# Linear attention and mixture of experts on one core: two expert tiles inside the last attention chunk

## The chip, the cores and the metric

The kernel runs on one core of a Trainium2 chip. Its time is the device time of one execution in microseconds (us); a run is compared by the median of several executions. Profiled executions come with a trace, whose span is a little shorter than the device time of the same execution.

## The reference

The input is one sequence x of 2048 tokens, 128 wide. Two blocks follow each other, each with a residual and a layer norm without weights. The first is causal linear attention with 16 heads of 8, the second a mixture of 8 experts of which each token takes 2.

```python
q = elu(x @ Wq.T) + 1; k = elu(x @ Wk.T) + 1; v = x @ Wv.T      # 16 heads of 8
kv_cumsum = cumsum(k outer v, axis=tokens); k_cumsum = cumsum(k, axis=tokens)
out = einsum(q, kv_cumsum) / clip(einsum(q, k_cumsum), 1e-6)
x = layernorm(x + out @ Wo.T)
logits = (x * rsqrt(mean(x*x) + 1e-6) / sqrt(128) * router_scale) @ router_w
probs = softmax(logits); the two largest logits are taken, their probs renormalised
act = gelu(x @ gate0[e].T) * (x @ gate1[e].T)                  # 256 wide
x = layernorm(x + sum over the two experts of weight[e] * scale[e] * act @ linear[e])
```

## The kernel before, in words

The attention works on 16 chunks of 128 tokens, in 4 groups of 4. The expert part works on 39 tiles of 128 rows: each token's row is scattered twice into a DRAM buffer `zbuf`, once into each chosen expert's region, and tiles are read back from there, all rows of one tile belonging to one expert. The results are scattered into `both`, read back as `pl`, summed with the residual and normalised.

No scheduler is involved: each engine runs its own instruction list in the order in which the code writes it, and semaphores tie the lists together.

**Chunk loop.** `groups()` calls `step(g, m, route)` on each engine. In a step, TensorE projects chunk m+3 (`project`), forms the prefix sums of chunk m-1 (`prefix`, six matmuls), turns the attention output of chunk m-2 (`turn_o`), adds chunk m-1 to the running state (`state`), multiplies by that state (`inter`) and writes y of chunk m-2 (`put_out`). VectorE attends chunk m-1 (`attend`: three `prod`, one `num`, then `state_m`, the sum, `den`, `rden` and `o`). ScalarE makes the features' inputs and copies; GpSimd forms the outer products k x v (`outer`, 128x1152), square roots by a power (`roots`), and issues the row scatters (`scatter`, two DMAs per chunk).

**Routing**, per group of 4 chunks, is laid between the pieces of `attend` by `between(i)`: `choose` finds the two largest logits, `ranks` (TensorE) counts the rows of each expert, `weigh_and_place` gives weights and slots. In the kernel before, `choose(g-1)` lies in the step with route 0, `weigh_and_place(g-1)` in that with route 1. The last group has no such step behind it: its routing lies behind the attention and in the first tiles.

**Tile table.** `table(p, i)` (VectorE) decides, in three phases, which expert and which rows each tile takes: tiles 0 to 8 need groups 0 and 1 scattered, tiles 9 to 16 group 2, tiles 17 to 38 group 3.

**Tile loop.** Per tile: a fetch by SP, `turn_in` (transpose), `gates` (the two gate projections, 512 columns), gelu on ScalarE, `activate` on VectorE, `turn_act` (two transposes), `output` (two matmuls), `take` on VectorE (copy to SBUF) and `place` on GpSimd (the scatter into `both`). `tiles()` runs them with lags, so that iteration k holds `turn_in(k)`, `gates(k-1)`, `output(k-3)` and `turn_act(k-2)`. Before the loop and in its first iteration `keep_warm` issues matmuls on zeros.

Of the kernel before, what the change touches and what calls it, by code (L numbers as in the profile page):

```python
# [14 lines left out]
P = 128  # L15
# [26 lines left out]
PHASES = len(QUOTA) - 1  # L42
MOST = max(b - a for a, b in zip(QUOTA, QUOTA[1:]))
# [39 lines left out]
def build(nc, xT, wqkv, wo, rw, rscale, pes, gate_w, lin_w, consts, out):  # L83
# [4 lines left out]
    with ExitStack() as ctx:  # L88
# [107 lines left out]
        rank_ps = [B[7 if g == GROUPS - 1 else 0][:, 3 * D:3 * D + (GROUP + 1) * E] for g in range(GROUPS)]  # L196
        sum_ps = {g: B[i][:, 0:PAIR * D] for i, g in zip(SUM_BANKS, PE_PAIRS)}
        gate_ps, zinT_ps, actT_ps = B[0:2], B[2:4], B[4:6]
# [84 lines left out]
        dve_steps = sem("dve_steps")  # L283

# [41 lines left out]

        def yout_ps(k):

            return B[6 + (k % 2 if k >= QUOTA[-2] else 0)][:, 0:D]

        def tiles(eng, *stages, beside=lambda k: None):

            for k in range(TILES + max(lag for lag, _ in stages)):
                for lag, stage in stages:
                    if 0 <= k - lag < TILES:
                        stage(k - lag, (k - lag) % BUFS)
                beside(k)
# [4 lines left out]
        def _(sp):  # L342
# [44 lines left out]
            def fetch_phase(p):  # L387
                ahead = range(QUOTA[p], min(QUOTA[p] + 8, QUOTA[p + 1], BUFS if p < PHASES - 1 else TILES))
# [35 lines left out]
        def _(pool):  # L424
# [26 lines left out]
            def scatter(g, part=range(GROUP)):  # L451

                pool.wait_ge(route_done, g + 1)
                if is_last(g):
                    pool.wait_ge(v_z_done, GROUP // 2)
                    pool.wait_ge(z_done, CHUNKS - GROUP // 2)
                else:
                    pool.wait_ge(z_done, GROUP * (g + 1))
                for j in part:
                    for r in range(K):  # L460
                        pool.indirect_dma_start(  # L461
                            zbuf, bass.IndirectOffsetOnAxis(ap=slot[:, g, r, j:j + 1].bitcast(U32), axis=0),
                            rows[:, GROUP * g + j, r, :], None).then_inc(scattered[g], 16)

            def step(g, m, route):
                if exists(g, m + 2):
                    outer(g, m + 2)
                if route == 0:
                    roots(g - 1)
                if route == 0:  # L470
                    if g >= 2:
                        scatter(g - 2, (2,))
                if route == 1 and g >= 2:
                    scatter(g - 2, (3,))
                if route == 2:
                    scatter(g - 1, (0,))
                if route == 3:
                    scatter(g - 1, (1,))
# [3 lines left out]
            for g in range(GROUPS):  # L482
                for m in range(2, 6):
                    step(g, m, m - 2 if g else None)
            last = GROUPS - 1
            scatter(last - 1, (2,))
# [3 lines left out]
            scatter(last - 1, (3,))  # L490
            scatter(last)
# [9 lines left out]
            for k in range(TILES):  # L501
# [19 lines left out]
        def _(pe):  # L521
# [61 lines left out]
            def ranks(g):  # L583
# [8 lines left out]
                else:  # L592
                    pe.wait_ge(act_in, 3 * min(CHUNKS, GROUP * (g + 1) + GROUP + 3))
                to = rank_ps[g]
                pe.matmul(to, const("ones")[0:1, :],
                          base[0:1, :].unsqueeze(1).to_broadcast([1, GROUP + 1, E]), start=True, stop=False)
                n = GROUP * E
                pe.matmul(to[:, 0:n], stri_b[:, :], ind[:, :], start=False, stop=False)
                for by in range(1, GROUP + 1):
                    mm = pe.matmul(to[:, by * E:], ones_b[:, :], ind[:, 0:n + E - by * E], start=False,  # L600
                                   stop=by == GROUP)
                mm.then_inc(rank_done, 1)

            def clear_state():
                pe.matmul(state_ps, zero[:, 0:P], zero[:, :], start=True, stop=False, skip_group_check=True)\
                  .then_inc(state_zero, 1)

            def keep_warm(n, to=B[6]):
                for _ in range(n):
                    pe.matmul(to[:, 0:H * HE], zero[:, 0:P], zero[:, :], start=True, stop=True)  # L610

# [4 lines left out]
            def step(g, m, route):  # L616
# [17 lines left out]
                if route == 2:  # L634
                    if exists(g, m - 1):
                        prefix(g, m - 1)
                    pe.wait_ge(rank_used, g)
                    if exists(g, m + 3):
                        project(g, m + 3)
                else:  # L640
                    if exists(g, m + 3):
                        project(g, m + 3)
                    if exists(g, m - 1):
                        prefix(g, m - 1)
                if isinstance(g, int) and g == 0 and m == 2:
                    pe.wait_ge(fold_used, 2)
                if exists(g, m - 2):
                    turn_o(g, m - 2)
                if exists(g, m - 1):
                    state(g, m - 1)  # L650
                    inter(g, m - 1)
                if route == 1:
                    ranks(g - 1)
                if exists(g, m - 2):
# [5 lines left out]
            last = GROUPS - 1  # L660

            expert = [pe.alloc_register(f"expert{b}") for b in range(4)]

            def look_up(k):

                if k in QUOTA:
                    pe.wait_ge(table_done, QUOTA.index(k) + 1)
                pe.reg_load(expert[k % 4], tile_e[0:1, at(k)])

            def expert_of(k):  # L670
                return pe.snap(expert[k % 4], min_val=0, max_val=E - 1)

            def turn_in(k, b):
                pe.wait_ge(zin_loaded[b], 16 * (k // BUFS + 1))

                pe.transpose(zinT_ps[b % 2][:, 0:P], zin[:, b, 0:D], const("ident")).then_inc(zinTp_done, 1)  # L676

            def gates(k, b):
                e = expert_of(k)
                w = w_g[:, bass.ds(e, 1), :].rearrange("p e h -> p (e h)")  # L680
                pe.wait_ge(zinT_done, k + 1)
                after(pe, act_done, k - 1)

                pe.matmul(gate_ps[b % 2][:, :], zinT[:, b % 2, :], w, start=True, stop=True).then_inc(gate_done, 1)  # L684
                if k + 1 < TILES:
                    look_up(k + 1)

            def output(k, b):
                e = expert_of(k)
                pe.wait_ge(actT_done, k + 1)  # L690
                if k == QUOTA[-2]:
                    pe.wait_ge(rank_used, GROUPS)
                after(pe, yout_done, k if k <= QUOTA[-2] else k - 1)

                for h in range(HB):
                    mm = pe.matmul(yout_ps(k), actT[:, b % 2, h, :],  # L696
                                   w_l[:, bass.ds(e * (HB * D) + h * D, D)], start=(h == 0), stop=(h == HB - 1))
                mm.then_inc(yp_done, 1)

            def turn_act(k, b):  # L700
                pe.wait_ge(act_done, k + 1)

                for h in range(HB):
                    mm = pe.transpose(actT_ps[b % 2][:, h * P:(h + 1) * P], act[:, b % 2, h * P:(h + 1) * P],  # L704
                                      const("ident"))
                mm.then_inc(actTp_done, 1)

            def beside(k):
                if k == 0:
                    keep_warm(3)  # L710
# [580 lines left out]
```

## Time and profile before

| | us |
|---|---|
| median of 3 runs (185.61 to 186.28) | 186.26 |
| the profiled execution | 185.34 |
| its span | 183.5 |
| PE busy | 158.4 (86%) |
| VectorE (DVE) busy | 124.4 (68%) |
| GpSimd (POOL) busy | 121.7 (66%) |
| ScalarE (ACT) busy | 81.1 (44%) |

The span has three parts: chunks until about 92 us, tiles until about 162 us, and the sums with the second layer norm. The shares are means over parts with different limits, so each part is read by itself. PE is TensorE; SP issues the plain DMAs.

### The profile page before, as it was taken

The numbers are of one execution on the slowest core, as the hardware profiler recorded it, in microseconds if no ns is written. First come the engines' busy times: TensorE is split into PE (matmuls) and PEld (weight loads), VectorE is DVE, ScalarE is ACT, GpSimd is POOL, SyncE is SP. The second block draws the span as 40 slices with busy tenths as digits, with TensorE's granted clock in tenths as the row PEclk, the third lists the DMA queues.
The fourth block names the chain that finished last, engine by engine and source line by source line (L and its number), as shares of the span: only waits on it lengthen the run. The fifth ranks groups of instructions, "written<-read, shape, count | busy, mean of one in ns | idle before, by whom it ended". The sixth has DMA issues, their size and how long they took to land.

```text
span 183.5 us, 3375 instructions
## 1 busy us (share of the span) xinstructions
PE 158.4 (86%) x799; PEld 110.0 (60%) x799; DVE 124.4 (68%) x445; ACT 81.1 (44%) x294; POOL 121.7 (66%) x109
## 2 busy tenths in 40 slices
PE   7998999978997989479668999999999999889920
PEld 5765765644554656446544776677766777569610
DVE  0279999999999999999987674444344443402960
ACT  2444444445443532127226555565555655400560
POOL 7696555554889998880776777777778756640850
PEclk9999999999999699999999999999999999999996
DMA  4798000000010000011610544554433211117751
GB/s 121 189 416 352 0 5 2 0 0 0 15 33 16 29 29 31 31 44 42 152 44 29 119 123 134 167 132 117 116 98 105 76 40 36 43 43 256 233 162 38
DMA packets 16658, 16.59 MB, mean 90 GB/s; under 512 B 2704, under 2 KB 14480, under 8 KB 16512
## 3 DMA queue, kind: packets, MB, share of 16 engines
q1 hardware_dynamic: 13248, 10.64, 19.8%
q0 software_dynamic: 2304, 4.69, 7.6%
q10 hardware_dynamic: 1088, 1.05, 1.7%
q8 instruction: 8, 0.13, 0.3%
q14 instruction: 10, 0.08, 0.2%
HBM read 9.64 MB, written 6.73 MB: 89 GB/s over the span
## 4 chain that ended last, share of the span: by engine, by line
PE 41%; DVE 32%; issue 11%; DMA 5%; POOL 4%; ACT 2%; DVEq 1%; POOLq 0%; ACTq 0%; SPq 0%
PE bank L684 18%; DVE prod L937 11%; PE bank L696 10%; DVE num L944 7%; PE bank L704 5%; POOL zbuf L461 3%; DMA pl<-both 3%; PE bank L676 2%; DVE bank L955 2%; DVE qk L909 2%; PE bank L526 2%; DVE state_m L922 2%; DVE rden L961 2%; PE bank L610 2%; PE bank L732 1%
## 5 line engine op out<-in xcount | busy, mean ns | idle before, releaser
L497 POOL DMA_INDIRECT both<-yout,zin x39 | 37.3, 957 | 15.3 <-DVE yout L1177 8.9
L442 POOL TENSOR_TENSOR kv<-v,qk 128x1152 f32<-128x1152 f32 x16 | 34.9, 2180 | 16.3 <-DVE qk L909 16.2
L684 PE MATMUL bank<-w_g,zinT 128*128 x78 | 40.0, 595 | 0.6 <-ACT zinT L850 0.6
L461 POOL DMA_INDIRECT zbuf<-rows,slot x32 | 31.5, 983 | 13.6 <-issue 7.8
L696 PEld LDWEIGHTS bank<-w_l,actT 128*128 128x128 f32 x156 | 23.1, 190 | 19.7 <-issue 17.0
L541 PE MATMUL bank<-kv,C 128*128 128x432 f32 (+1 forms) x96 | 34.9, 501 | 0.0
L1177 DVE COPY yout<-bank 128x128 f32<-128x128 f32 x39 | 11.3, 291 | 33.1 <-PE bank L696 33.0
L541 PEld LDWEIGHTS bank<-kv,C 128*128 128x128 f32 x96 | 17.7, 198 | 13.4 <-issue 13.2
L696 PE MATMUL bank<-w_l,actT 128*128 x156 | 24.0, 276 | 1.1 <-ACT actT L860 1.1
L937 DVE TENSOR_TENSOR prod<-bank,qk 128x432 f32<-128x432 f32 (+1 forms) x48 | 23.7, 548 | 0.0
L855 ACT ACTIVATE gelu<-bank 128x256 f32<-128x256 f32 x39 | 15.0, 385 | 16.8 <-PE bank L684 16.8
L944 DVE TENSOR_REDUCE num<-prod 128x144 f32<-128x1152 f32 x16 | 21.6, 1353 | 0.5
L860 ACT COPY actT<-bank 128x256 f32<-128x256 f32 x39 | 14.5, 372 | 11.6 <-PE bank L704 11.6
L1170 DVE SCALAR_TENSOR_TENSOR act<-gelu,zin,bank 128x256 f32<-128x256 f32 x39 | 18.4, 472 | 1.1 <-ACT gelu L855 1.1
L759 ACT COPY oT<-bank 128x128 f32<-128x128 f32 x16 | 4.3, 270 | 27.2 <-PE bank L563 27.2
L526 PE MATMUL bank<-w_qkv,xTs 128*128 128x384 f32 x32 | 14.1, 523 | 1.4 <-ACT v L745 1.1
L610 PE MATMUL bank<-zero 128*128 128x144 f32 x90 | 14.3, 315 | 1.1 <-DVE zero L889 1.1
L704 PE MATMUL bank<-C,act 128*128 128x128 f32 x78 | 14.9, 273 | 0.0
L610 PEld LDWEIGHTS bank<-zero 128*128 128x128 f32 x90 | 13.6, 216 | 2.0 <-DVE zero L889 1.1
L909 DVE SCALAR_TENSOR_TENSOR qk<-eqk,rqk 128x256 f32<-128x256 f32 x16 | 8.7, 543 | 7.8 <-ACT rqk L742 7.8
L563 PE MATMUL bank<-C,o 128*128 128x128 f32 x16 | 5.0, 313 | 9.3 <-DVE o L965 9.0
L741 ACT ACTIVATE eqk<-bank 128x256 f32<-128x256 f32 x16 | 6.1, 380 | 13.9 <-PE bank L526 13.3
(123 smaller groups left out, 259.6 us busy)
## 6 DMA issues: line engine op xcount, KB each, us to landing
zin<-zbuf SPq DMA_DIRECT2D x39, 65.0 KB, 2.0
w_g<-in_gate_w SPq DMA_DIRECT2D x4, 512.0 KB, 8.0
w_l<-in_lin_w SPq DMA_DIRECT2D x1, 1024.0 KB, 10.6
pl<-both SPq DMA_DIRECT2D x4, 256.0 KB, 4.9
pl<-both ACTq DMA_DIRECT2D x4, 256.0 KB, 5.5
out<-pl SPq DMA_DIRECT2D x8, 128.0 KB, 1.8
both<-yout,zin POOLq DMA_INDIRECT x39, 2.3
zbuf<-pads SPq DMA_DIRECT2D x8, 65.0 KB
```

The source lines that it names most:

```text
L442: pool.tensor_tensor(kv[:, s, :].rearrange("p (h e d) -> p h e d", e=HE, d=HD), a, b, ALU.mult).then_inc(kv_done, 1)
L461: pool.indirect_dma_start(zbuf, bass.IndirectOffsetOnAxis(ap=slot[:, g, r, j:j + 1].bitcast(U32), axis=0), rows[:, GROUP * g + j, r, :], N ...
L497: pool.indirect_dma_start(both, bass.IndirectOffsetOnAxis(ap=zin[:, b, D + 1:D + 2].bitcast(U32), axis=0), yout[:, b, :], None).then_inc(p ...
L526: pe.matmul(qkv_ps[:, 0:3 * D], xTs[:, n, :], w_qkv[:, :], start=True, stop=True)\
L541: pe.matmul(pre_ps[b][:, 0:c1 - c0], const("tri"), kv[:, s, c0:c1], start=True, stop=True)\
L610: pe.matmul(to[:, 0:H * HE], zero[:, 0:P], zero[:, :], start=True, stop=True)
L684: pe.matmul(gate_ps[b % 2][:, :], zinT[:, b % 2, :], w, start=True, stop=True).then_inc(gate_done, 1)
L696: mm = pe.matmul(yout_ps(k), actT[:, b % 2, h, :], w_l[:, bass.ds(e * (HB * D) + h * D, D)], start=(h == 0), stop=(h == HB - 1))
L704: mm = pe.transpose(actT_ps[b % 2][:, h * P:(h + 1) * P], act[:, b % 2, h * P:(h + 1) * P], const("ident"))
L937: ve.tensor_tensor(prod[:, h0 * HE * HD:h1 * HE * HD].rearrange("p (h e d) -> p h e d", e=HE, d=HD), pre_ps[b][:, 0:cols].rearrange("p (h ...
L944: ve.tensor_reduce(num[:, :], prod[:, :].rearrange("p (c d) -> p c d", d=HD), AX.X, ALU.add).then_inc(summed, 1)
L1170: ve.scalar_tensor_tensor(out=act[:, b % 2, :], in0=gelu[:, b % 2, :], scalar=zin[:, b, D:D + 1], in1=gate_ps[b % 2][:, HID:2 * HID], op0= ...
```

## The change

1. The routing of groups 0 to 2 is moved one step ahead: `choose(g)` into the step that still writes y of the group's last chunk, `weigh_and_place(g)` into the step after it, and `table(0)` from the fourth step of group 2 to its second.
2. The tables count their own steps (`tb`, semaphore `table_steps`), so that table and routing instructions can be laid between each other.
3. The ranks of groups 0 to 2 are accumulated in the bank of the attention state (bank 5), in columns that one wider clearing matmul zeroes at the start; they lay in the projection's bank before, and the projection had to wait for their reading.
4. GpSimd's scatters move with the routing; the last outer product now stands behind all of group 1's scatters, and two placements stand before the last group's scatter.
5. `turn_in` of tiles 0 and 1 is done in the step of the last chunk's attention, `gates` of both and `turn_in(2)` in the step behind it. 9 pairs of filler matmuls (6 and 3) are dropped. The gelu table is loaded on ScalarE one step earlier.
6. The last group's routing lies between the steps of the first tiles; its ranks stand before `output(1)`.
7. `output` alternates between banks 7 and 6 from tile 0; it did so from tile 17 on.

```diff
-        rank_ps = [B[7 if g == GROUPS - 1 else 0][:, 3 * D:3 * D + (GROUP + 1) * E] for g in range(GROUPS)]
+        rank_ps = [B[5][:, H * HE + RANKS * g:H * HE + RANKS * (g + 1)] for g in range(GROUPS - 1)]
+        rank_ps.append(B[7][:, 3 * D:3 * D + RANKS])
+        cleared_ps = B[5][:, 0:2 * (H * HE)]
...
-            return B[6 + (k % 2 if k >= QUOTA[-2] else 0)][:, 0:D]
+            return B[7 - k % 2][:, 0:D]
...
+                if k == 1:
+                    pe.wait_ge(yout_done, 1)
+                    ranks(last)
                 pe.wait_ge(actT_done, k + 1)
-                if k == QUOTA[-2]:
+                if k == 0:
+                    pe.wait_ge(ssq_done, CHUNKS)
+                if k == 2:
                     pe.wait_ge(rank_used, GROUPS)
-                after(pe, yout_done, k if k <= QUOTA[-2] else k - 1)
+                after(pe, yout_done, k - 1)
...
+                if is_last(g) and m == GROUP:
+                    pe.wait_ge(rank_used, last)
+                    pe.wait_ge(act_in, 3 * CHUNKS)
+                    turn_in(0, 0)
+                if is_last(g) and m == GROUP + 1:
+                    gates(0, 0)
+                    gates(1, 1)
+                    turn_in(2, 2)
...
-                if is_last(g) and m < GROUP + 1:
-                    keep_warm(6 if m == GROUP else 4, B[1])
+                if is_last(g) and m < GROUP:
+                    keep_warm(4, B[1])
...
-            tiles(pe, (0, turn_in), (1, gates), (3, output), (2, turn_act), beside=beside)
+            tiles(pe, (0, EARLY + 1, turn_in), (1, EARLY, gates), (3, 0, output), (2, 0, turn_act))
...
             def step(g, m, route):
                 def between(i):
-                    if route is not None:
-                        parts[route](g - 1, i)
-                    if route == 3 and g == GROUPS // 2 and i >= 3:
+                    if m == GROUP + 1:
+                        choose(g, i)
+                    if route == 0:
+                        if i == 3:
+                            scale_gap(g - 1)
+                        weigh_and_place(g - 1, i)
+                    if route == 1 and g == GROUPS // 2 and i >= 3:
                         table(0, i - 3)
...
-            tiles(ve, (3, take), (1, activate), beside=beside)
+            tiles(ve, (1, EARLY, activate), (0, 0, beside), (3, 0, take))
```

TensorE, end of the chunk loop. In the kernel before, behind the last chunk's `prefix` (L541) come `turn_o` (L563), `state`, `inter`, `put_out` (L569, L570) and six filler pairs (L610), and then the last `turn_o`, `put_out` and tile 0 (`turn_in` L676, `gates` L684):

```order
L541 MATMUL bank<-kv,C 128x288
L563 MATMUL bank<-C,o 128x128
L548 MATMUL bank<-v,qk 128x144
L555 MATMUL bank<-state_m,qT 128x144
L569 MATMUL bank<-C,xTs 128x136
L570 MATMUL bank<-w_oc,oT 128x136
L610 MATMUL bank<-zero 128x144 x6
L563 MATMUL bank<-C,o 128x128
L569 MATMUL bank<-C,xTs 128x136
L570 MATMUL bank<-w_oc,oT 128x136
L668 TENSOR_LOAD tile_e
L676 MATMUL bank<-C,zin 128x128
```

In the changed kernel the same place reads (`turn_in` L641, `gates` L651, `turn_o` L574, `put_out` L580 and L581):

```order
L641 MATMUL bank<-C,zin 128x128
L574 MATMUL bank<-C,o 128x128
L566 MATMUL bank<-state_m,qT 128x144
L641 MATMUL bank<-C,zin 128x128
L580 MATMUL bank<-C,xTs 128x136
L581 MATMUL bank<-w_oc,oT 128x136
L629 TENSOR_LOAD tile_e
L651 ISA
L651 MATMUL bank<-w_g,zinT 128x512
L629 TENSOR_LOAD tile_e
```

The filler and the last `state` are gone; two transposes of tiles stand among the last chunk's work, and both `gates` stand ahead of the last `turn_o`.

GpSimd, from the third-last outer product (L442) on; L461 are row scatters, L448 roots, L489 the exponential, L497 placements. Before:

```order
L442 TENSOR_TENSOR kv<-v,qk 128x1152
L461 DMA zbuf<-rows,slot 18304x130 x2
L442 TENSOR_TENSOR kv<-v,qk 128x1152
L461 DMA zbuf<-rows,slot 18304x130 x2
L442 TENSOR_TENSOR kv<-v,qk 128x1152
L461 DMA zbuf<-rows,slot 18304x130 x2
L448 TENSOR_TENSOR root<-vare,C 128x8
L461 DMA zbuf<-rows,slot 18304x130 x10
L448 TENSOR_TENSOR root<-vare,C 128x8
L489 TENSOR_TENSOR r_elog<-C,r_dlog 128x4
L461 DMA zbuf<-rows,slot 18304x130 x10
L497 DMA both<-yout,zin 6016x128 x39
```

In the changed kernel (L450 outer product, L468 scatter, L456 roots, L499 exponential, L505 placement):

```order
L450 TENSOR_TENSOR kv<-v,qk 128x1152
L468 DMA zbuf<-rows,slot 18304x130 x4
L456 TENSOR_TENSOR root<-vare,C 128x8
L468 DMA zbuf<-rows,slot 18304x130 x4
L450 TENSOR_TENSOR kv<-v,qk 128x1152
L468 DMA zbuf<-rows,slot 18304x130 x8
L456 TENSOR_TENSOR root<-vare,C 128x8
L499 TENSOR_TENSOR r_elog<-C,r_dlog 128x4
L505 DMA both<-yout,zin 6016x128 x2
L468 DMA zbuf<-rows,slot 18304x130 x8
L505 DMA both<-yout,zin 6016x128 x37
```

Eight scatters and the roots of group 2 now stand between the last two outer products, eight scatters instead of ten before the last roots, and two placements ahead of the last eight scatters.

VectorE, the end of the last group's `choose`. Before, it runs to its end at L1030, and only then comes tile 0's `activate` (L1170):

```order
L986 TENSOR_REDUCE r_k<-r_key 128x4
L977 TENSOR_TENSOR ind<-C,r_k 128x32
L977 TENSOR_TENSOR r_gap<-r_m 128x4
L1026 TENSOR_TENSOR ind<-ind 128x32
L1030 TENSOR_TENSOR r_dlog<-r_gap,root 128x4
L1170 SCALAR_TENSOR_TENSOR act<-gelu,zin,bank 128x256
```

In the changed kernel tile 2's `activate` (L1154) stands in the middle of `choose`, with the table's last part (L1014 to L1144) behind it, and tile 0's `take` (L1161) behind the whole:

```order
L1154 SCALAR_TENSOR_TENSOR act<-gelu,zin,bank 128x256
L1043 SCALAR_TENSOR_TENSOR r_rest<-ind,y 128x32
L1014 TENSOR_REDUCE r_m<-r_rest 128x4
L1014 TENSOR_REDUCE tr_f<-pskip 1x8
L1009 TENSOR_SCALAR tile_e<-te_f 1x8
L1141 SCALAR_TENSOR_TENSOR done_rows<-taken,done_rows 128x8
L1144 SCALAR_TENSOR_TENSOR tile_r<-C,done_rows,tr_f 1x8
L1054 TENSOR_TENSOR ind<-ind 128x32
L1060 TENSOR_TENSOR r_dlog<-r_gap,root 128x4
L1161 COPY yout<-bank 128x128
```

So three tiles are activated before the last group's choice is complete, and the first `take` waits for that choice in VectorE's list.

## Rows read from the trace of the kernel before

**Rows 1.** Stretches: length, then busy us (instructions) per engine, granted clock, DMA

```profile
61.00:65.00 4.00, 4.00 (x15) 2.60 (x14) 3.93 (x15) 1.84 (x7) 3.81 (x3) 0.57 0.11 33
94.00:98.00 4.00, 2.16 (x12) 0.92 (x11) 2.32 (x12) 1.50 (x5) 3.45 (x4) 1.00 0.05 17
102.00:160.00 58.00, 57.45 (x318) 40.33 (x317) 26.90 (x90) 32.58 (x105) 41.70 (x44) 1.00 0.37 103
```

**Rows 2.** Chain that ended last, tile loop and its end: start us, us, what

```profile
105.42 0.86 PE bank L684 x2
...
157.56 0.86 PE bank L684 x2
...
162.41 2.25 DMA both<-yout,zin
```

**Rows 3.** Timeline, VectorE in the last chunks: start us, us, engine, line

```profile
65.69 1.48 DVE L937 TENSOR_TENSOR prod<-bank,qk 128x432 f32<-128x432 f32 x3
...
69.74 0.41 DVE L909 SCALAR_TENSOR_TENSOR qk<-eqk,rqk 128x256 f32<-128x256 f32 x1
...
70.07 1.48 DVE L937 TENSOR_TENSOR prod<-bank,qk 128x432 f32<-128x432 f32 x3
...
76.28 1.47 DVE L937 TENSOR_TENSOR prod<-bank,qk 128x432 f32<-128x432 f32 x3
...
81.95 1.49 DVE L937 TENSOR_TENSOR prod<-bank,qk 128x432 f32<-128x432 f32 x3
...
86.65 1.48 DVE L937 TENSOR_TENSOR prod<-bank,qk 128x432 f32<-128x432 f32 x3
...
90.45 0.29 DVE L965 TENSOR_TENSOR o<-bank,rden 128x128 f32<-128x128 f32 x1
```

**Rows 4.** Timeline, TensorE and ScalarE in the step before the last chunk

```profile
81.46 0.33 PE L563 MATMUL bank<-C,o 128*128 128x128 f32 x1 [1.08 <-DVE o L965]
...
82.41 1.69 ACT L783 ACTIVATE rows<-y,root 128x256 f32<-128x256 f32 x4
...
84.33 2.10 PE L541 MATMUL bank<-kv,C 128*128 128x432 f32 x6
...
84.54 1.28 ACT L817 ACT_TABLE_LOAD   x1
```

**Rows 5.** Timeline, first tiles: gates and gelu

```profile
93.56 1.02 PE L684 MATMUL bank<-w_g,zinT 128*128 x2
...
96.98 0.38 ACT L855 ACTIVATE gelu<-bank 128x256 f32<-128x256 f32 x1
97.21 1.12 PE L684 MATMUL bank<-w_g,zinT 128*128 x2 [0.58 <-ACT zinT L850]
...
103.63 1.02 PE L684 MATMUL bank<-w_g,zinT 128*128 x2
```

**Rows 6.** Timeline, VectorE behind the attention: table, then choice

```profile
90.66 0.16 DVE L1083 SCALAR_TENSOR_TENSOR nt_i<-base,C 128x8 int32<-128x8 f32 x1
...
93.01 0.21 DVE L1114 SCALAR_TENSOR_TENSOR tile_r<-C,done_rows,tr_f 1x8 int32<-1x8 f32 x1
...
93.15 0.17 DVE L986 TENSOR_REDUCE r_m<-y 128x4 f32<-128x32 f32 x1
...
95.60 0.19 DVE L1026 TENSOR_TENSOR ind<-ind 128x32 bf16<-128x32 f32 x1
```

**Rows 7.** Timeline of GpSimd: outer product, roots, last group's scatters

```profile
71.29 2.18 POOL L442 TENSOR_TENSOR kv<-v,qk 128x1152 f32<-128x1152 f32 x1
...
94.30 1.69 POOL L448 TENSOR_TENSOR root<-vare,C 128x8 f32<-128x8 f32 x1
...
100.96 0.96 POOL L461 DMA_INDIRECT zbuf<-rows,slot  x1 [1.14 <-DVE slot L1059]
...
109.80 0.96 POOL L461 DMA_INDIRECT zbuf<-rows,slot  x1 [0.30 <-issue]
```

**Rows 8.** DMA issues: median us from issue to landing at the end

```profile
zin<-zbuf SPq DMA_DIRECT2D x39, 65.0 KB, 2.0
```

More of the change, by code:

```diff
@@ L387, in fetch_phase @@
             def fetch_phase(p):
[L388 removed]
+                ahead = range(QUOTA[p], QUOTA[p] + (8 if p == 0 else 0))
                 sp.wait_ge(table_done, p + 1)
@@ L465, in step @@
             def step(g, m, route):
-                if exists(g, m + 2):
+                n = GROUP * g + m + 2
+                if n < CHUNKS - 1:
                     outer(g, m + 2)
[L468 to L478, printed above, removed]
+                if n == CHUNKS - 1:
+                    scatter(1, (1,))
+                if m == GROUP + 1 and not is_last(g):
+                    roots(g)
+                if g == 1 and 3 <= m < 5:
+                    scatter(0, (m - 3,))
+                if g == 2 and m < 4:
+                    scatter(0, (m,))
+                if g == 2 and m == 4:
+                    scatter(1, (0,))
+                if g == 2 and m == 5:
+                    scatter(1, (2, 3))
+                    outer(g, m + 2)
             for m in range(-2, 2):
@@ L483, in _ @@
                 for m in range(2, 6):
-                    step(g, m, m - 2 if g else None)
+                    step(g, m, None)
             last = GROUPS - 1
-            scatter(last - 1, (2,))
+            scatter(last - 1)
             roots(last)
@@ L499, in place @@
                     yout[:, b, :], None).then_inc(placed[b], 16)
-            for k in range(TILES):
+            for k in range(EARLY):
+                place(k)
+            scatter(last)
+            for k in range(EARLY, TILES):
                 place(k)
@@ new lines, in gates @@
+            def gates(k, b):
+                e = expert_of(k)
+                w = w_g[:, bass.ds(e, 1), :].rearrange("p e h -> p (e h)")
+                pe.wait_ge(zinT_done, max(k + 1, EARLY))
+                if k < EARLY:
+                    pe.wait_ge(qT_done, CHUNKS)
+                after(pe, act_done, k - 1)
+                pe.matmul(gate_ps[b % 2][:, :], zinT[:, b % 2, :], w, start=True, stop=True).then_inc(gate_done, 1)
+                if k + 1 < TILES:
+                    look_up(k + 1)
@@ L612, in _, with turn_act @@
+            def turn_act(k, b):
+                pe.wait_ge(act_done, k + 1)
+                for h in range(HB):
+                    mm = pe.transpose(actT_ps[b % 2][:, h * P:(h + 1) * P], act[:, b % 2, h * P:(h + 1) * P],
+                                      const("ident"))
+                mm.then_inc(actTp_done, 1)
             pe.wait_ge(zero_done, 1)
@@ L659, in _ @@
-            groups(pe, step)
[L660 to L676, printed above, removed]
@@ L700, in turn_act @@
[L700 to L710, printed above, removed]
-                if k == 1:
-                    ranks(last)
-            for i in range(GROUP):
-                pe.wait_ge(wg_loaded[i], 16)
+                if is_last(g) and m < GROUP:
+                    keep_warm(4, B[1])
@@ L1120, in _, with activate, take @@
-            parts = (choose, weigh_and_place, nothing, nothing)
+            last = GROUPS - 1
+            def activate(k, b):
+                ve.wait_ge(gelu_done, k + 1)
+                ve.scalar_tensor_tensor(out=act[:, b % 2, :], in0=gelu[:, b % 2, :], scalar=zin[:, b, D:D + 1],
+                                        in1=gate_ps[b % 2][:, HID:2 * HID], op0=ALU.mult, op1=ALU.mult)\
+                  .then_inc(act_done, 1)
+            def take(k, b):
+                ve.wait_ge(yp_done, k + 1)
+                ve.tensor_copy(yout[:, b, :], yout_ps(k)).then_inc(yout_done, 1)
@@ L1137, in step @@
                     if is_last(g):
-                        for i in range(6):
-                            table(1, i)
-                        choose(GROUPS - 1, 3)
-                        choose(GROUPS - 1, 4)
-                        choose(GROUPS - 1, 5)
+                        activate(0, 0)
+                        activate(1, 1)
+                        table(1, 0)
+                        table(1, 1)
+                        for i in range(3, 6):
+                            choose(last, i)
+                            table(1, i - 1)
```

286 lines of the change are left out of this document (147 added, 139 removed).

## The prediction, made before the changed kernel was run

> **What bounds the kernel now.** I read the table of stretches first. In the tile loop TensorE is busy 57.45 of 58.00 us at full granted clock, while VectorE has 26.90 and GpSimd 41.70 [rows 1]; from 94 to 98 us, where the first tiles should start, TensorE is busy only 2.16 of 4.00 [rows 1]. The chain that ended last says the same: from 105.42 to 157.56 it is nothing but TensorE's matmuls, 32 tiles at 1.63 us each, and it leaves the loop through the last placement at 162.41 [rows 2]. In the chunk loop VectorE sets the pace: its `prod` triples follow each other without a gap that another engine ends [rows 3].
>
> The change takes no TensorE work from a tile, so the loop keeps its 1.63 us and everything behind the last placement keeps its length. What the change can give is read at one place: how much sooner the loop reaches its steady pace. Before, the gates of tile 5 begin at 103.63 [rows 5], and from there each tile costs 1.63. I work out when they begin now.
>
> **Chunk loop: nothing.** Ahead of the last chunk's attention the same instructions lie between VectorE's attention pieces as before: three choices, three weighings, one table. Only their steps change. Before, the last three steps took 6.21 (table), 5.67 (choice) and 4.70 (weighing), and a plain one 4.38, which holds the feature instruction of 0.41 that the last steps lack [rows 3]. Now the last three are choice, weighing and a plain one of 4.38 - 0.41 = 4.0. The sum up to the last chunk is unchanged, so its attention would still start at 86.65; the two before it start at 82.65 and 77.95, about 0.7 to 1.7 later than theirs did.
>
> **The last chunk's start: 0.2 us lost.** The short last step leaves TensorE less room. Its list from `turn_o` to the end of the next `prefix` took 81.46 to 86.43, 4.97 us, with ranks and filler in it [rows 4]. Now `o` of chunk 13 is ready at 82.6, and `inter` behind it needs a copy on ScalarE that stands behind two normalisations (four took 1.69) and the table load of 1.28, which has moved one step ahead [rows 4]. The gap's scaling is done at about 80.9 (77.95 plus `prod` and `num`), exponential and normalisations to 82.2, load to 83.5, copy, `inter` at 83.8, then `put_out` and the four filler pairs, and the six matmuls of 2.10 from 85.7 to 87.8. VectorE's first `prod` is just in time, its third ends at 88.3 instead of 88.1. So `o` of chunk 15 ends at about 90.9, against 90.45 + 0.29 = 90.74 [rows 3].
>
> **Tiles 0 and 1: most of the gain.** The two transposes fit behind `prefix` (87.7 to 88.7). Gates 0 start at about 89.4 and gates 1 at 90.3, against 93.56 and 97.21 [rows 5]. The price is put on the last chunk: two gelus of 0.38 [rows 5] and a copy stand on ScalarE ahead of its `oT`, so the last `put_out` starts at about 92.0 and y is there at 93.0. The dropped nine filler pairs are covered by this work. Gates 2 follow at 92.8; `output(0)` waits for ScalarE's variances and copy until 94.0; gates 3 start at 94.8.
>
> **What is late next.** Output 1 now has the last group's ranks ahead of it, and these wait for tile 0's `take`, which stands behind the whole last choice on VectorE. Queued behind this wait on TensorE are `turn_act(2)`, `turn_in(5)` and gates 4, on which all later tiles hang. Alone, the table took 90.66 to 93.22 and the choice 93.15 to 95.79 [rows 6]. Now two of the table's six parts lie before y is ready; the choice (2.64), the rest of the table (about 1.75), one `activate` (0.47), gap scaling and `take` (0.5) follow from 93.0. Laid end to end they need 5.3 us, to 98.3. Woven they need less, since the choice is a chain of 13 dependent instructions of some 0.2 each, with room between them: in the attention a choice added only 5.67 - 4.00 = 1.67 us instead of 2.64 [rows 3, 6]. I take 4.5 us: `take` ends at 97.5. Then ranks (0.5), output 1 at 98.1, gates 4 at 98.8, gates 5 at 100.5. The other wait, the last roots, does not bind: eight scatters from 84.3 put the roots at 94.2 to 95.9, as before (94.30 + 1.69) [rows 7]; ScalarE's normalisation waits there, but tile 4's transposed input is copied by 96.6, 2.2 us before its gates.
>
> 103.63 - 100.5 = 3.1 us gained [rows 5].
>
> **GpSimd and SP, cost nothing with this cover.** The last outer product (2.18 [rows 7]) now ends at about 84.2, behind group 1's scatters and the roots of group 2; TensorE wants it at 85.7, so 1.5 us of cover. The last group's scatters start at about 102.1, not 100.96, as its slots come at 100.6 and `place(1)` stands ahead; one takes (109.80 - 100.96) / 7 = 1.26 [rows 7], so the eight are issued by 111.9 and 37 placements, 1.26 each, could start their last at 157.7. The loop hands over its last tile at 162.41 - 3.1 = 159.3 [rows 2], later, so GpSimd is not the bound; cover 1.6. Tile 17 needs all scatters landed plus a fetch of 2.0 [rows 8]: about 117 against a transpose due at 118.1; cover 1.
>
> **Costed at nothing:** the wider clearing matmul (144 more columns at the start, while VectorE waits for features); the ranks' new bank and the projection's dropped wait (the projection ran ahead of VectorE); the second output bank (the loop has the same 1.63 on both sides of tile 17 [rows 2]); SP's row look-ups, which now precede each fetch of the second and third phase, since those fetches follow placements at 1.26 apiece.
>
> **Sum.** 185.34 for the profiled execution, less 3.1, is 182.2. That execution lies 0.9 below the median shown, 186.26; against the median I forecast 183.2. Bounds: no weaving gain on VectorE 2.3 us; a weaving as good as in the attention, with `output(0)` and not the take as the next limit, 4.2 us: 184.0 to 182.0.
>
> **The clock, weighed.** The change drops filler from a stretch in which TensorE already idles. The trace of before shows 94 to 98 us at 2.16 of 4.00 busy and a granted clock of 1.00, and 61 to 65 us at 0.57 although the engine was busy throughout [rows 1]; the first row speaks against a fall at the loop's start, and the new stretch is about as busy as the old one. The Trainium skill (TensorE: Matmul & The Clock Gate, Part 1) says that the throttled clock is the default and activity releases it; by that rule filler is what the loop's opening lives on, and dropping it invites the lower of the two levels, 1.2 GHz. No row here shows such a fall at that place. By the row the sum stays at 183.2; by the rule it is the last rival's.
>
> **Rivals.**
> - *Fetch or placement late* (gain 1 to 2.3; 185.3 to 184.0). Placement and scatter landings have covers of 1.0 to 1.6 us. If the last slots come 2 us later, the eight scatters, tile 17 and all placements shift, and the gain shrinks by what exceeds the cover. For it: GpSimd has 41.70 busy of 58 in the loop [rows 1], so a late start is made up by only 1.63 - 1.26 = 0.37 a tile. Against: 39 tiles make up 14 us.
> - *No difference* (186.3). The last roots stand behind eight scatters, and scale, weights and normalisation behind the roots. If the outer product and scatters are each held 4.3 us longer than I found (1.2 of cover on the scaling, then 3.1), the early tiles stall for the same thing as before and the gain is gone. That is three and a half scatters; nothing in GpSimd's rows makes it wait that long.
> - *Slower, by the clock* (186.3 plus 1.6 per tile). At half clock a tile of 1.63 us takes up to 3.27. A fall at the loop's opening decides against the change once it lasts two tiles (2 x 1.63 = 3.3 us lost); four tiles give 189.7. A stretch like 61 to 65 would cost about 4 x 0.43 = 1.7 and leave a gain.
>
> **How the numbers follow.** Forecast (1.9 to 4.3 gained) 0.65; late fetch or placement 0.14; no difference 0.12; slower 0.09. Faster by over 0.5% (0.9 us, about what a measurement of this kernel tells from no change) 0.79; within 0.12; slower 0.09. For 8 in 10 the range takes the forecast, the late fetch and a little beyond: 181.9 to 185.5.
>
> **What would show it.** Right: attention of the last chunk starts near 86.7; gates 0 and 1 near 89.4 and 90.3; tile 0's `take` near 97.5, followed at once by ranks; gates 5 near 100.5 and 1.63 a tile from there, no stall at tile 17; placements waiting for `yout` at the end. Wrong: a `prefix` waiting for GpSimd; TensorE idle until after 98.5 at output 1; a gap ahead of tile 17's transpose; placements still back to back at the end; a granted clock under 1.00 in the first tiles; a last stage of another length.

## The result, and the profile after

The changed kernel takes 185.08 us (median; 184.34 to 187.53), the kernel before 186.90 beside it (185.61 to 187.99). The ratio is 0.9932, 95% interval 0.9908 to 0.9955: 1.3 us faster (0.8 to 1.7), inside the range of 181.9 to 185.5, but less than half of the 3.1 us that the forecast was made of. The ratio is taken over undisturbed executions, so it need not be that of the medians. The profiled execution took 184.98, span 183.1.

The gates on TensorE show how much of the gain arrived (timeline of the changed kernel: start us, us, engine, line, operation; the first row is gates 0 and 1 together, the others gates 2 to 5):

```profile
91.20 1.98 PE L651 MATMUL bank<-w_g,zinT 128*128 x4 [0.53 <-issue]
94.88 1.02 PE L651 MATMUL bank<-w_g,zinT 128*128 x2
96.89 1.02 PE L651 MATMUL bank<-w_g,zinT 128*128 x2
100.62 1.02 PE L651 MATMUL bank<-w_g,zinT 128*128 x2
102.26 1.02 PE L651 MATMUL bank<-w_g,zinT 128*128 x2
```

Gates 5 begin at 102.26 against 103.63 [rows 5]: 1.37 us gained, not 3.1. The five starts lie 1.8, 2.1, 2.1, 1.8 and 1.8 us behind the forecast's 89.4, 92.8, 94.8, 98.8 and 100.5. The distances among them are within 0.4 us of the forecast, so the new weave of the tile steps does about what was worked out, and the delay is older than the first gate. The stretches of [rows 1] (same columns) show no fall of the clock at the loop's opening, where filler was dropped:

```profile
94.00:98.00 4.00, 3.79 (x18) 2.14 (x18) 3.79 (x28) 2.52 (x12) 2.63 (x2) 1.00 0.10 33
104.00:160.00 56.00, 55.02 (x302) 38.30 (x300) 25.40 (x87) 30.81 (x99) 41.13 (x43) 1.00 0.35 100
```

**The first loss** is on VectorE, in the attention of chunk 13, which carries group 2's weighing. Its timeline (rows answering [rows 3]; `prod` opens chunks 13, 14 and 15) and GpSimd's beside it (answering [rows 7]):

```profile
77.31 1.48 DVE L965 TENSOR_TENSOR prod<-bank,qk 128x432 f32<-128x432 f32 x3
80.72 2.95 DVE L1005 TENSOR_TENSOR pe<-pes_b,ind 128x64 f32<-128x64 f32 x1
84.86 1.47 DVE L965 TENSOR_TENSOR prod<-bank,qk 128x432 f32<-128x432 f32 x3
88.89 1.48 DVE L965 TENSOR_TENSOR prod<-bank,qk 128x432 f32<-128x432 f32 x3
```

```profile
80.40 0.96 POOL L468 DMA_INDIRECT zbuf<-rows,slot  x1 [0.31 <-issue]
81.38 2.19 POOL L450 TENSOR_TENSOR kv<-v,qk 128x1152 f32<-128x1152 f32 x1
```

The product `pe`, 128x64, takes 2.95 us. The view of this tile has its four executions (ns, shortest/median/longest):

```profile
L1005 DVE TENSOR_TENSOR pe<-pes_b,ind x4: 215/215/2947, 39.8 to 100.6; 128x64 f32<-128x64 f32 x4
```

The long one ends at 83.67, as GpSimd's last outer product ends (81.38 + 2.19 = 83.57). So the step from chunk 13 to 14 takes 7.55 us where 4.70 was forecast, and the last attention starts at 88.89 instead of 86.65: 2.24 us late and not 2.85, since chunk 13 starts at 77.31, 0.64 ahead of the forecast's 77.95. The view of the chain that ended last has all 2.95 us in it.

**The second loss** lies at tile 17. The chain around it (start us, us, what), then TensorE's gates of tile 15, tile 17's transpose and the gates behind it:

```profile
113.03 5.16 DMA zbuf<-rows,slot
...
118.27 0.31 SPq L376
...
118.81 1.84 DMA zin<-zbuf
```

```profile
118.58 1.02 PE L651 MATMUL bank<-w_g,zinT 128*128 x2
120.70 0.33 PE L641 MATMUL bank<-C,zin 128*128 128x128 f32 x1 [0.43 <-DMA zin<-zbuf]
120.99 1.12 PE L651 MATMUL bank<-w_g,zinT 128*128 x2
122.72 0.59 PE L651 MATMUL bank<-w_g,zinT 128*128 x1
```

The last group's last scatter is issued at 113.03 and lands 5.16 us later; tile 17's fetch follows it, and two sets of gates are 2.41 and 1.73 us apart instead of 1.63: 0.88 us lost. SyncE's timeline shows a large neighbour, the 455 KB of padding rows issued 0.44 us ahead of that scatter:

```profile
112.59 0.43 SPq L393 DMA_DIRECT2D zbuf<-pads  x1
```

The end of the loop has the form that was forecast: the last placements wait for VectorE's `yout`, and the last is issued at 161.91, against 162.41 [rows 2]: 1.37 - 0.88 = 0.49 sooner.

```profile
161.91 0.96 POOL L505 DMA_INDIRECT both<-yout,zin  x1 [0.37 <-DVE yout L1161]
```

The two profiled executions differ by 185.34 - 184.98 = 0.36 us, not by the 1.3 of the ratio: the trace of the kernel before is of an execution shorter than all 20 beside the changed kernel (185.61 at the least). So the traces place the two losses, but the rest of the measured gain is in no trace.

### The profile page after: what moved, and what is told of

It is laid out like the page before. It is cut to its first block, busy times and chain, and to the rows that moved or that the text cites. A ratio compares the mean times of both kernels' runs of the same rounds, so it can differ in the third digit from the quotient of the medians.

```text
span 183.1 us, 3336 instructions
## 1 busy us (share of the span) xinstructions
PE 153.9 (84%) x779; PEld 105.7 (58%) x779; DVE 126.4 (69%) x445; ACT 81.2 (44%) x294; POOL 122.0 (67%) x109
## 4 chain that ended last, share of the span: by engine, by line
DVE 36%; PE 29%; issue 12%; DMA 11%; POOL 6%; ACT 1%; SPq 1%; ACTq 1%; DVEq 1%; POOLq 0%
PE bank L651 12%; DVE prod L965 11%; PE bank L668 6%; DVE num L972 6%; POOL zbuf L468 4%; DMA pl<-both 4%; PE bank L676 3%; DMA zbuf<-rows,slot 3%; DMA xTs<-in_xT 2%; DVE bank L983 2%; DVE pe L1005 2%; DVE qk L937 2%; PE bank L641 2%; DVE state_m L950 2%; DVE rden L989 2%
## 5 line engine op out<-in xcount | busy, mean ns | idle before, releaser
L505 POOL DMA_INDIRECT both<-yout,zin x39 | 37.5, 961 | 15.0 <-DVE yout L1161 7.8
L450 POOL TENSOR_TENSOR kv<-v,qk 128x1152 f32<-128x1152 f32 x16 | 34.9, 2180 | 17.2 <-DVE qk L937 17.1
L651 PE MATMUL bank<-w_g,zinT 128*128 x78 | 40.0, 596 | 0.5 <-issue 0.5
L1154 DVE SCALAR_TENSOR_TENSOR act<-gelu,zin,bank 128x256 f32<-128x256 f32 x39 | 18.7, 479 | 30.6 <-ACT gelu L843 30.6
L468 POOL DMA_INDIRECT zbuf<-rows,slot x32 | 31.5, 985 | 10.3 <-issue 8.2
L552 PE MATMUL bank<-kv,C 128*128 128x432 f32 (+1 forms) x96 | 33.7, 487 | 0.0
L552 PEld LDWEIGHTS bank<-kv,C 128*128 128x128 f32 x96 | 17.0, 190 | 13.2 <-issue 12.7
L574 PE MATMUL bank<-C,o 128*128 128x128 f32 x16 | 5.0, 314 | 13.1 <-DVE o L993 13.1
L676 PE MATMUL bank<-C,act 128*128 128x128 f32 x78 | 14.9, 273 | 0.0
L937 DVE SCALAR_TENSOR_TENSOR qk<-eqk,rqk 128x256 f32<-128x256 f32 x16 | 9.2, 574 | 7.1 <-ACT rqk L759 7.1
L574 PEld LDWEIGHTS bank<-C,o 128*128 128x128 f32 x16 | 2.2, 139 | 18.9 <-DVE o L993 18.7
L651 PEld LDWEIGHTS bank<-w_g,zinT 128*128 128x128 f32 x78 | 11.8, 191 | 1.4 <-issue 1.1
L1161 DVE COPY yout<-bank 128x128 f32<-128x128 f32 x39 | 11.0, 283 | 2.0 <-PE bank L668 2.0
L620 PE MATMUL bank<-zero 128*128 128x144 f32 x72 | 10.9, 306 | 1.1 <-DVE zero L917 1.1
```

Source lines behind the costliest of these rows:

```text
L450: pool.tensor_tensor(kv[:, s, :].rearrange("p (h e d) -> p h e d", e=HE, d=HD), a, b, ALU.mult).then_inc(kv_done, 1)
L468: pool.indirect_dma_start(zbuf, bass.IndirectOffsetOnAxis(ap=slot[:, g, r, j:j + 1].bitcast(U32), axis=0), rows[:, GROUP * g + j, r, :], N ...
L505: pool.indirect_dma_start(both, bass.IndirectOffsetOnAxis(ap=zin[:, b, D + 1:D + 2].bitcast(U32), axis=0), yout[:, b, :], None).then_inc(p ...
L552: pe.matmul(pre_ps[b][:, 0:c1 - c0], const("tri"), kv[:, s, c0:c1], start=True, stop=True)\
L1154: ve.scalar_tensor_tensor(out=act[:, b % 2, :], in0=gelu[:, b % 2, :], scalar=zin[:, b, D:D + 1], in1=gate_ps[b % 2][:, HID:2 * HID], op0= ...
```

## The experiments

Theory: a VectorE product that reads both operands from SBUF stands still while GpSimd multiplies an outer product; the change moved the last outer product behind group 1's scatters, where it meets such a product. Rivals: ScalarE's table load (81.53 to 82.83, moved into this step too) or the matmuls hold VectorE; or moving the product back only hands the delay to the scatters. For tile 17: the large padding transfer slows the last scatter, or the scatter is slow of itself.

Kernels 1 to 4 ran together, with the kernel before at 186.82 us beside them; 5 to 8 together, with it at 186.80. All times are medians, ratios are to the kernel before.

**1. The outer product ahead of the scatters again.**

```diff
-                if n < CHUNKS - 1:
+                if n < CHUNKS:
                     outer(g, m + 2)
...
                     scatter(1, (2, 3))
-                    outer(g, m + 2)
```

> Only change: GpSimd multiplies chunk 15's outer product ahead of group 1's scatters (where the kernel before had it), no longer behind them. Theory A (a VectorE product whose two operands both lie in SBUF stands still until GpSimd's running outer product ends, so pe12's 2.95 us in the third weighing is that outer product's): pe12 back to 0.2-0.25 us, the attention step of chunk 13 about 4.9 us instead of 7.55, chunk 15's first product at about 86.7 instead of 88.89, tile 5's gates at about 100.3 instead of 102.26; the kernel 1.5 to 2.0 us under the changed kernel, with tile 17 still late by about 0.8. Rival B (the hold comes from something else in that stretch: ScalarE's table load at 81.53-82.83, or the matmuls beside it): pe12 stays near 2.9 us and the time within 0.4 us of the changed kernel. Rival C (the step gets its 2 us back, but group 1's scatters, now 2.2 us later, hand tile 0's rows to the fetch later, and the last chunk waits for them): gates of tile 5 no earlier than 101.5, gain under 0.8 us.

Measured: 182.96 us, ratio 0.9803 (0.9762 to 0.9844). `pe` took 0.21 us again. The profiled execution itself was one of the longest (184.28): TensorE's granted clock fell just in the third weighing, 0.73 over 73 to 82 us, so its steps can't be read, and kernel 8 looks again.

```profile
73.00:82.00 9.00, 7.03 (x33) 5.52 (x32) 8.69 (x37) 3.09 (x15) 7.70 (x7) 0.73 0.11 34
```

**2. GpSimd's order as changed, but no product with two SBUF operands in that weighing.** `pes_ps` and `w12_ps` are free columns of bank 6.

```diff
+                if psum and i == 5:
+                    copy(pes_ps, pes_b[:, :], last=1)
-                if i == 4:
-                    tt(pe12[:, :, :, :], pes_b[:, :]...
+                if i == (5 if psum else 4):
+                    tt(pe12[:, :, :, :], pe_in...
...
-                    tt(w12[:, 1], w12[:, 0], A["elog"], ALU.mult)
+                    tt(w[:, 1], w[:, 0], A["elog"], ALU.mult)
```

> GpSimd's order stays as in the changed kernel (the outer product of chunk 15 behind the scatters, beside the third weighing). In the third weighing alone, the two products that read two SBUF operands read one of them from PSUM: pes_b is copied to a free part of bank 6 (one more VectorE copy of about 0.1 us), and w12 lives there too; pe12 stands behind the inter add instead of ahead of it. Theory A (only products with both operands in SBUF stand still): pe12 about 0.25 us though the outer product still runs beside it for 2.2 us, attention step of chunk 13 about 5.0 us instead of 7.55, tile 5's gates about 100.5, the kernel 1.5 to 2.0 us under the changed kernel. Rival B1 (any VectorE instruction of this kind stands still, or the two engines slow one another whatever the operands): the step stays at 7 us or more, time within 0.4 us of the changed kernel. Rival B2 (VectorE waits for ScalarE's table load or a matmul): the same, step above 7 us.

Measured: 182.85 us, ratio 0.9795 (0.9752 to 0.9838). Timeline of VectorE and GpSimd in this step:

```profile
77.28 1.48 DVE L967 TENSOR_TENSOR prod<-bank,qk 128x432 f32<-128x432 f32 x3
...
81.10 0.23 DVE L1007 TENSOR_TENSOR pe<-bank,ind 128x64 f32<-128x64 f32 x1
81.35 2.19 POOL L452 TENSOR_TENSOR kv<-v,qk 128x1152 f32<-128x1152 f32 x1
81.36 0.22 DVE L1016 TENSOR_REDUCE pe_of<-pe 128x8 f32<-128x64 f32 x1
...
81.51 1.28 ACT L855 ACT_TABLE_LOAD   x1
...
81.86 0.15 DVE L1007 TENSOR_TENSOR bank<-bank,r_elog 128x4 f32<-128x4 f32 x1
82.05 0.17 DVE L1007 TENSOR_TENSOR rows<-bank,pe_of 128x8 f32<-128x8 f32 x1
...
82.46 1.48 DVE L967 TENSOR_TENSOR prod<-bank,qk 128x432 f32<-128x432 f32 x3
86.50 1.48 DVE L967 TENSOR_TENSOR prod<-bank,qk 128x432 f32<-128x432 f32 x3
```

The outer product, the table load and the matmuls stand where they stood, and VectorE runs past all of them: the step takes 5.18 us. That rules out the table load and the matmuls. `pe` itself stands one piece later here and ends as the outer product's record begins; the products at 81.86 and 82.05 and the first `prod` of chunk 14 lie within that record. The gates of this execution are, but for half a microsecond, those of the prediction:

```profile
88.86 1.98 PE L653 MATMUL bank<-w_g,zinT 128*128 x4 [0.38 <-issue]
...
99.92 1.02 PE L653 MATMUL bank<-w_g,zinT 128*128 x2
```

**3. The large padding transfer at the start.**

```diff
             sp.dma_start(w_l[:, :], lin_w).then_inc(wl_loaded, 16)
+            sp.wait_ge(pads_done, 1)
+            sp.dma_start(zbuf[SPARE:, :]..., pads[:, E:, :]).then_inc(padded, 16)
...
-                sp.dma_start(zbuf[SPARE:, :]..., pads[:, E:, :]).then_inc(padded, 16)
```

> Only change: the one large transfer of padding rows (455 KB) leaves SyncE's queue right after the weights at the start, instead of at 112.59 just ahead of the last scatter. Theory A (the last scatter's 5.16 us to land, against 2.3 to 2.8 for the others, is the large transfer's share of the DMA engines, and tile 17 waits for it): the last scatter lands in 2.3 to 3.0 us, tile 17's fetch goes out at about 115.9 instead of 118.8, its turn is on time at about 119.9, and the kernel is 0.6 to 0.9 us under the changed kernel. Rival B (the scatter's own rows or descriptors make it slow): landing stays above 4.5 us, time within 0.2 us. Rival C (tile 17 is on time, but its time is given back in the placements behind it): fetch earlier as in A, time within 0.2 us.

Measured: 184.35 us, ratio 0.9884 (0.9850 to 0.9918); the intervals of this and of the changed kernel overlap, so the time alone does not settle the gain of some 0.7 us. The trace shows the mechanism: the last scatter lands in 2.3 us instead of 5.16. SyncE's waits from 108 to 124 us (line waited for: us in total, times, longest), first of the changed kernel, then of this one:

```profile
SPq L403 <- DMA zbuf<-rows,slot: 4.5, 1, 4.5
```

```profile
SPq L404 <- DMA zbuf<-rows,slot: 2.6, 1, 2.6
```

Tile 17's transpose waits for nothing and the gates keep 1.63 us throughout. `pe` still takes 2.93. One thing is not told apart: ahead of this fetch SyncE waits for the padding transfer itself too (`padded` in the code), and in kernel 2 that transfer took 5.6 us to land. The view puts the wait down to the scatter; whether the transfer alone would have held the fetch as long is not shown.

**4. Both edits (1 and 3).**

> Both edits: the outer product of chunk 15 ahead of the scatters, and the large padding transfer early. Theory A (two independent losses of about 1.9 and 0.8 us): 2.3 to 2.8 us under the changed kernel, near 182.5 where the changed kernel has 185.1, that is, 3.6 to 4.1 us under the kernel before. Rival (one loss hides the other: with the tiles sooner, tile 17 is late by more and only one counts): no better than the better of the two single edits, at most 2.0 under the changed kernel.

Measured: 184.08 us, ratio 0.9846 (0.9807 to 0.9884). The theory missed: the two gains don't add. With the outer product moved alone, the padding transfer goes out 1.2 to 1.6 us ahead of the last scatter instead of 0.44, and tile 17 loses only 0 (kernel 8) to 0.17 us (kernel 1). The transfer still delays tile 17's fetch in these two: it goes out 4.87 and 5.09 us behind the start of the last scatter, against 2.87 in kernel 3 and 5.78 in the changed kernel. But the loop covers some 4.9, so there is next to nothing for the early transfer to give. That the pair comes out 1.1 us above the single edit is not explained; their intervals overlap. Between the profiled executions of kernels 4 and 8 (184.31 and 183.29), 0.73 us is there by 22.36, where kernel 8 starts the same `prod` at 21.63, and kernel 6, without the early transfer, starts it at 22.49. So the traces do not show that the early transfer costs anything.

**5. Operands in PSUM and the early padding transfer (2 and 3).**

> The operands of the third weighing in PSUM, and the large padding transfer early, together. Theory A (the hold is the one steady loss; tile 17 is late only where the large transfer is issued within half a microsecond of the last scatter): tile 5's gates at about 99.9, no tile after it more than 0.1 us late, the time 182.0 to 182.9, within 0.5 us of the kernel with the operands in PSUM alone. Theory A' (both losses are steady and add): 1.5 us or more below 183, near 181.9. Rival (an early padding transfer costs something of its own, as its pairing with the outer product moved seemed to): 183.5 or more.

Measured: 182.77 us, ratio 0.9803 (0.9771 to 0.9834), as with the operands alone. In kernel 2 tile 17 was on time already: the padding transfer went out 1.71 us ahead of the last scatter, and the gates kept 1.63 us. This and kernel 2 are the best versions, some 4.0 us under the kernel before and 2.0 under the changed one on the same chip.

**6. The changed kernel again.**

> The changed kernel itself, on the same chip as the edits, for a second profile of it. If tile 17's lateness is steady: the last scatter again takes about 5 us to land and tile 17's gates come 2.4 us behind tile 16's instead of 1.63. If it depends on how close the large padding transfer and the last scatter happen to fall: a landing between 2.4 and 5.2 us and a loss of 0 to 0.9 us. The hold of pe12 is the same in either: 2.9 to 3.0 us. Time 185.1 give or take 0.5; ratio to the kernel before 0.991 to 0.995.

Measured: 184.77 us, ratio 0.9915 (0.9886 to 0.9944). `pe` took 2.93 us, the last scatter landed in 5.04 (the padding transfer issued 0.39 ahead of it), and the gates behind tile 17's transpose came 2.34 us after the ones before. Both losses stand in both profiled executions of this kernel. The chain around tile 17, and the gates:

```profile
113.78 5.04 DMA zbuf<-rows,slot
```

```profile
119.34 1.02 PE L651 MATMUL bank<-w_g,zinT 128*128 x2
121.39 0.33 PE L641 MATMUL bank<-C,zin 128*128 128x128 f32 x1 [0.36 <-DMA zin<-zbuf]
121.68 1.12 PE L651 MATMUL bank<-w_g,zinT 128*128 x2
```

**7. The kernel before, with the late outer product alone.**

```diff
-                if exists(g, m + 2):
+                if exists(g, m + 2) and GROUP * g + m + 2 < CHUNKS - 1:
                     outer(g, m + 2)
...
                     scatter(g - 2, (3,))
+                if route == 1 and is_last(g):
+                    outer(g, GROUP - 1)
```

> The kernel before, with one part of the change alone: GpSimd multiplies chunk 15's outer product behind group 1's scatters, at about 80.4, instead of at 71.29. There it meets the choosing of group 2 (79.05 to 81.87), which has products whose operands both lie in SBUF (r_eq, r_key, ind), instead of one held by 0.65 us at 72.85. Theory A (such products stand still until the outer product ends): one of them takes about 2 us instead of 0.15 to 0.19, chunk 14's first product starts 1.3 to 2.0 us later than 81.95 less the 0.5 us that nt_i gets back, and the kernel is 1.0 to 1.9 us slower than before. Rival B (the loss belongs to the changed kernel's third weighing, its table load or its matmuls): every product of the choosing keeps 0.15 to 0.2 us, and the time is that of before within 0.4 us. Rival C (chunk 15's prefix matmuls wait for the late outer product instead): chunk 14 starts on time and chunk 15's first product is late.

Measured: 189.14 us, ratio 1.0153 (1.0119 to 1.0188): this one move makes the kernel before 2.3 us slower by the medians. VectorE's timeline in chunk 13, with the choice of group 2, and GpSimd's outer product:

```profile
75.89 1.47 DVE L939 TENSOR_TENSOR prod<-bank,qk 128x432 f32<-128x432 f32 x3
...
79.96 2.91 DVE L1017 SCALAR_TENSOR_TENSOR r_rest<-ind,y 128x32 f32<-128x32 f32 x1
...
84.28 1.49 DVE L939 TENSOR_TENSOR prod<-bank,qk 128x432 f32<-128x432 f32 x3
```

```profile
80.63 2.18 POOL L442 TENSOR_TENSOR kv<-v,qk 128x1152 f32<-128x1152 f32 x1
```

Another product with both operands in SBUF, in another kernel and with no table load beside it, takes 2.91 us, until the outer product ends at 82.81. The step takes 8.39 us against 5.67 [rows 3]. The loss exceeds the 1.0 to 1.9 expected; the hold is 2.7 us long, where some 1.8 was expected, and in the profiled execution the clock also fell (0.62 over 82 to 91 us), and chunk 15's first `prod` waited 0.82 us for its prefix matmuls, so a part of rival C is in it.

**8. The outer product ahead of the scatters, once more.**

> The outer product ahead of the scatters once more, on the same chip as the others: its first profiled execution had TensorE at half its clock for some microseconds in the third weighing, so that its steps there could not be read. Theory A: chunk 14 starts at about 82.3 and chunk 15 at about 86.4 to 86.7; the first tile's rows come from group 1's scatters, now 2.2 us later, so a wait of the first turn for its fetch of 0 to 0.5 us; time within 0.5 us of the kernel with the operands in PSUM, 1.5 to 2.5 us under the changed kernel. Rival C (the later scatters take the gain back): the first turn waits 1 us or more for its fetch, the time within 1 us of the changed kernel.

Measured: 183.07 us, ratio 0.9819 (0.9782 to 0.9856), 1.7 under the changed kernel beside it. Timeline: GpSimd's outer product, VectorE in the third weighing, and TensorE's turns of tiles 0 and 1 and first gates.

```profile
72.08 2.20 POOL L450 TENSOR_TENSOR kv<-v,qk 128x1152 f32<-128x1152 f32 x1
```

```profile
79.94 0.96 POOL L468 DMA_INDIRECT zbuf<-rows,slot  x1 [0.30 <-issue]
...
80.73 0.21 DVE L1004 TENSOR_TENSOR pe<-pes_b,ind 128x64 f32<-128x64 f32 x1
...
82.14 1.47 DVE L964 TENSOR_TENSOR prod<-bank,qk 128x432 f32<-128x432 f32 x3
```

```profile
87.63 0.30 PE L640 MATMUL bank<-C,zin 128*128 128x128 f32 x1 [0.47 <-DMA zin<-zbuf]
88.74 0.33 PE L640 MATMUL bank<-C,zin 128*128 128x128 f32 x1 [0.37 <-DMA zin<-zbuf]
89.82 1.98 PE L650 MATMUL bank<-w_g,zinT 128*128 x4 [0.28 <-issue]
```

The hold is gone: at 72.08 the outer product runs beside chunk 12's `prod` and `num`, which read at most one operand from SBUF. But the scatters behind it are later, the first tiles' rows with them, and the two turns wait 0.84 us for their fetches: gates 0 come at 89.82, 0.96 later than with the operands in PSUM, though the last attention starts 0.33 earlier (86.17). Rival C is true in part: it takes back about a microsecond of the 2.7.

## Why the prediction was right in direction and wrong in size

**The step that failed: "Chunk loop: nothing."** This step put the price of moving the last outer product at nothing for VectorE. It summed VectorE's instructions at the lengths they had in the rows before. The sum is right only while nothing else moves against them. Moving the outer product set it beside a product with two SBUF operands, and the third weighing took 7.55 us, not 4.70. A sign of it was in the trace before: `nt_i`, 0.16 us at 90.66 [rows 6], takes 0.65 at 72.85, within the outer product of 71.29 to 73.47 [rows 7].

```profile
72.85 0.65 DVE L1083 SCALAR_TENSOR_TENSOR nt_i<-base,C 128x8 int32<-128x8 f32 x1
```

The step on GpSimd gave this move only a cover of 1.5 us for TensorE and did not ask what VectorE does meanwhile. The Trainium skill (SBUF — State Buffer, Who interferes with whom) says that a VectorE instruction with two SBUF inputs contends with a GpSimd instruction that reads SBUF, the loser waiting for the whole of the other, and that one with at most one SBUF input does not. The traces agree on which instructions stand still: 2.95 and 2.91 us for products with two, 0.15 and 0.17 within the same outer product for those with one in PSUM (kernel 2). They do not agree for every GpSimd instruction: `root` reads SBUF too and held no such product (last section), and there the measurement decides. The same section lets the one that issues first go first; by the records `pe` starts 0.66 us ahead of the outer product and still waits, so either GpSimd's records start late or the order is decided elsewhere. That stays open.

**Tile 17: "cover 1".** This was a rival (fetch late, gain 1 to 2.3), and its sign, a gap ahead of tile 17's transpose, came true, though by a slow landing and not by late slots: the scatters were 1.9 us late, but so was the loop. The term that was too small is the landing. The forecast's 117 leaves 117 - 2.0 - 111.9 = 3.1 us from the end of the last issue to the fetch. It took 118.81 - 113.99 = 4.82 with the padding transfer 0.44 us ahead of that scatter, and 1.91 with it gone (kernel 3). Of the 1.7 too much, what was left of the cover took 0.8, and the loop lost 0.88.

**Step by step.** Last chunk's start: forecast a loss of 0.2 for TensorE's shorter list; not seen: chunk 15's `prod` lies 4.03 us behind chunk 14's (forecast 4.0), and its `o` ends 4.09 us behind that `prod`, as before (90.74 - 86.65). Tiles 0 and 1: gates 0 lie 2.31 us behind chunk 15's `prod` where the forecast had 2.75, in kernel 2 2.36; slightly better than worked out. What is late next: gates 0 to gates 5 take 11.06 us, forecast 11.1. The wait for tile 0's `take` is there, ahead of the ranks, and gates 4 come 3.73 us behind gates 3 (forecast 4.0):

```profile
99.29 0.41 PE L604 MATMUL bank<-base,C 1*128 1x40 f32 x2 [1.37 <-DVE yout L1161]
```

GpSimd: the last outer product ended at 83.57, forecast 84.2; the scatters start at 104.03 instead of 102.1, carried by the same delay (101.70 in kernel 2). The edits costed at nothing, the two output banks among them, show nothing: 1.63 us a tile on both sides. The clock: 1.00 where filler was dropped, as the row of before had it; the fall that the rule of the Trainium skill (TensorE: Matmul & The Clock Gate, Part 1) invites there is in neither profiled execution of the changed kernel.

**What the hold costs.** With it taken away (kernel 2), gates 5 begin at 99.92, which is 3.71 us under [rows 5]. So the hold costs 102.26 - 99.92 = 2.34 us at this place; the forecast was 0.6 us too careful elsewhere (in kernel 2 chunk 15 starts 0.15 sooner than forecast, and gates 0 lie 0.39 nearer to it), and the two leave the 1.76 by which it was missed. That kernel 2's 182.85 us lies so near the forecast's 183.2 is partly luck: it is 3.97 under the 186.82 beside it, where 3.1 under 186.26 was forecast.

## What to carry to other kernels

When an instruction is moved on GpSimd, look at what VectorE runs beside its new place: a short product with both operands in SBUF took 2.9 us instead of 0.2 beside an outer product here, while the same product with one operand in PSUM kept its 0.2. A cover of a microsecond must be set against the landing that a transfer has beside its neighbours: 5.0 to 5.2 us here, against 2.3 with the large one gone. Two losses that both lie ahead of the same loop need not add when mended; measure the pair.

## What the runs showed of the hardware

Not every GpSimd instruction holds VectorE. In the changed kernel the 1.68 us `root` (74.67 to 76.35) runs beside five products with two SBUF operands that take 0.15 to 0.19 each, the first of them shown here, and in kernel 8 a scatter beside `pe` at 0.21:

```profile
74.67 1.68 POOL L456 TENSOR_TENSOR root<-vare,C 128x8 f32<-128x8 f32 x1
...
74.80 0.18 DVE L1005 TENSOR_TENSOR r_eq<-y,r_m 128x32 f32<-128x32 f32 x1
```

By the records the held product starts ahead of the outer product, by 0.66 us in the changed kernel and 0.67 in kernel 7 (79.96 against 80.63), so it takes 2.9 us where the outer product has 2.19; why is open. And VectorE's tensor reduction with one SBUF input ran in 0.22 beside the outer product (kernel 2, 81.36).
